# Attention from raw turned x and centred weights, with s2 spread from diagonal blocks

### What does this kernel compute?

```python
# x: (B=16, N=512, D=128), adj: (512, 512); four residual stages
def _layernorm(x): return (x - mean(x, -1)) / sqrt(var(x, -1) + 1e-5)
def gat(h, adj, W, a):
    Wh = h @ W
    s1, s2 = Wh @ a[:128, 0], Wh @ a[128:, 0]
    e = s1[:, :, None] + s2[:, None, :]
    e = where(e >= 0, e, 0.2 * e)
    e = where(adj == 0, -inf, e)
    return softmax(e, -1) @ Wh
x = x + gat(_layernorm(x), adj, W, a)      # the change acts here
x = x + mamba2_block(_layernorm(x), ...)
x = x + graph_ode(_layernorm(x), adj, alpha, ...)   # 8 Euler steps with a Laplacian of adj
x = x + experts(_layernorm(x), ...)
```

### What was edited?

The host hands over x in two layouts, one as it stands in SBUF and one turned. Setup centres the weights (each column of W and of W a less its mean over the 128 features), so that raw turned x times these weights, scaled by the reciprocal deviation as it leaves PSUM, is Wh, s1 and s2. The normalizing on GpSimd, the turns and the copies of turned x go. s2 is a 130th column of the product. For the first three batches it is spread by fp32 products of a broadcast column with the identity. For the others GpSimd splits it in a high and a low fp32r half and multiplies the identity by both (8 blocks of 128 by 128), and TensorE sums these with two fp32r products of ones. Setup is smaller: x and turned x are loaded as they are needed, and the Laplacian, the mask, the statistics of the first batches and the output weights are made in the attention block. The products of L with own rows are eight halves in the loop, where they were one whole power in setup and six halves.

```diff
@@ setup
+                load_xt(sp, m, IN, 0)
+                load_x(sp, m, IN, 0)
+                load_x(sp, m, IN, 1)
+                load_xt(sp, m, IN, 1)
                 for t in range(T):
-                    sp.dma_start(ADJ[:, t, :], IN["adj"][t * P:(t + 1) * P, :]).then_inc(S(f"adj_loaded{t}"), 16)
+                    sp.dma_start(m.NEGM[:, t, :], IN["adj"][t * P:(t + 1) * P, :]).then_inc(m.adj_loaded, 16)
+                load_x(sp, m, IN, 2)
+                load_xt(sp, m, IN, 2)
+                load_x(sp, m, IN, 3)
...
+                dve.scalar_tensor_tensor(out=m.WEXT[:, :], in0=b_small[:, 256:386], scalar=-1.0 / P, in1=WRAW[:, :],
+                                         op0=ALU.mult, op1=ALU.add)
@@ attention, gpsimd
-                def norm(b):
-                    wait(pool, S("h_turned"), b - 1)
-                    wait(pool, S("x_rstd"), 2 * (b - m.FIRST + 1))
-                    for t in range(T):
-                        q = b * T + t
-                        pool.tensor_scalar(H[b % 2][:, t, :], m.X[:, q * P:(q + 1) * P], m.NMEAN[:, q:q + 1],
-                                           m.RSTD[:, q:q + 1], ALU.add, ALU.mult).then_inc(S("h_ready"), 1)
+                def diagonal_s2(b):
+                    u, column = b % 2, WH[b % RING][:, :, 129]
+                    pool.wait_ge(S("wh_ready0"), b + 1)
+                    pool.wait_ge(S("wh_ready1"), b + 1)
+                    wait(pool, S("s2_ready"), b - 1)
+                    pool.tensor_scalar(HL[u][:, 0, :], column, 1.0, None, ALU.mult).then_inc(S("s2_high"), 1)
+                    pool.wait_ge(S("s2_high"), b - 2)
+                    pool.tensor_tensor(HL[u][:, 1, :], column, HL[u][:, 0, :].bitcast(F32), ALU.subtract).then_inc(S("s2_low"), 1)
+                    pool.wait_ge(S("s2_low"), b - 2)
+                    halves = HL[u][:, :, :].bitcast(F32).rearrange("p k t -> p (k t)")
+                    pool.tensor_tensor(DG[u][:, :, :], m.IDENT[:, :].unsqueeze(1).broadcast_to([P, 2 * T, P]),
+                                       halves.unsqueeze(2).broadcast_to([P, 2 * T, P]), ALU.mult).then_inc(S("s2_diagonal"), 1)
...
                 for b in range(B + 2):
                     if 2 <= b <= B:
                         make_rstd(pool, m, S("stats1_kept"), b - 2).then_inc(S("rstd1"), 1)
-                    if 1 <= b and b + 4 < B:
-                        norm(b + 4)
-                    if m.FIRST <= b + 5 < B:
+                    if b + 3 < B:
+                        diagonal_s2(b + 3)
+                    if b + 5 < B:
                         x_rstd(b + 5)
                     if 2 <= b:
                         add_bias(b - 2)
@@ attention, vector
-                    dve.tensor_copy(WH[b % RING][:, 0:2, :], b_wh[0][:, 0:260].rearrange("p (t n) -> p t n", t=2)[:, :, 0:129])\
+                    dve.tensor_tensor(WH[b % RING][:, 0:2, :], b_wh[0][:, 0:260].rearrange("p (t n) -> p t n", t=2),
+                                      m.RSTD[:, b * T:b * T + 2].unsqueeze(2).broadcast_to([P, 2, 130]), ALU.mult)\
                        .then_inc(S("wh_ready0"), 1)
...
+                x_stats(0)
+                x_stats(1)
+                keep_wh(0)
+                for t in range(T):
+                    laplacian(t)
+                keep_wh(1)
+                x_stats(2)
+                keep_wh(2)
+                no_edges()
+                for t in range(T):
+                    diagonal(t)
+                dve.wait_ge(S("mask_known"), 1)
+                x_stats(3)
+                keep_wh(3)
+                mask(0, range(T))
+                tops(0)
+                out_weights()
+                mask(1, range(T))
+                tops(1)
+                x_stats(4)
@@ attention, tensor
                 def project(b):
-                    u = b % 2
-                    pe.wait_ge(S("ht_ready"), b + 1)
-                    wait(pe, S("masked"), b * T)
-                    pe.matmul(b_s2[:, :], m.WA2B[:, :], HTS[u][:, :], start=True, stop=True).then_inc(S("s2_ready"), 1)
+                    pe.wait_ge(m.xt_loaded[b % 4], 16 * (b // 4 + 1))
                     wait(pe, S("wh_ready0"), b)
                     wait(pe, S("wh_ready1"), b)
                     for t in range(T):
                         at = 130 * (t % 2)
-                        mm = pe.matmul(b_wh[t // 2][:, at:at + 129], HTS[u][:, t * P:(t + 1) * P], m.WEXT[:, :],
+                        mm = pe.matmul(b_wh[t // 2][:, at:at + 130], m.XT[b % 4][:, t * P:(t + 1) * P], m.WEXT[:, :],
                                        start=True, stop=True)
                     mm.then_inc(S("wh_product"), 1)
+
+                def spread_s2(b):
+                    wait(pe, S("masked"), b * T)
+                    if first_batches(b):
...
+                    else:
+                        pe.wait_ge(S("s2_diagonal"), b - 2)
+                        pe.wait_ge(S("ones_r"), 1)
+                        for k in range(2):
+                            mm = pe.matmul(b_s2[:, :], ONESR[:, :], DG[b % 2][:, k * T:(k + 1) * T, :], start=(k == 0), stop=(k == 1))
+                    mm.then_inc(S("s2_ready"), 1)
...
                 for b in range(B + 3):
                     if b < B:
                         turn(b, 0)
                         turn(b, 1)
+                    if b + 4 < B:
+                        project(b + 4)
                     if 3 <= b:
                         step_products(b - 3)
...
-                    if b + 3 < B:
-                        transposes(b + 3)
-                    if b < B:
                         turn(b, 3)
                         mix(b, 2)
                     if b + 3 < B:
-                        project(b + 3)
+                        spread_s2(b + 3)
@@ attention, scalar
-                    act.activation(WH[b % RING][:, 2:4, :], b_wh[1][:, 0:260].rearrange("p (t n) -> p t n", t=2)[:, :, 0:129], ACT.Copy)\
-                       .then_inc(S("wh_ready1"), 1)
+                    for t in (2, 3):
+                        q, at = b * T + t, 130 * (t - 2)
+                        mm = act.activation(WH[b % RING][:, t, :], b_wh[1][:, at:at + 130], ACT.Identity, scale=m.RSTD[:, q:q + 1])
+                    mm.then_inc(S("wh_ready1"), 1)
```

More of the change, by code:

```diff
@@ L153, in load_later, with load_x, load_xt @@
             later.append((rows[32 * c + 2:32 * c + 2 + 2 * HEADS, T * P:], IN["seg_right"]))
-    for dst, src in later:
-        sp.dma_start(dst, src).then_inc(m.later_loaded, 16)
-    sp.wait_ge(m.later_loaded, 16 * len(later))
+    return later
+def load_x(sp, m, IN, b):
+    sp.dma_start(m.X[:, b * N:(b + 1) * N], IN["x_rows"][b]).then_inc(m.x_loaded[b // 2], 16)
+def load_xt(sp, m, IN, b):
+    sp.dma_start(m.XT[b % 4][:, :], IN["x_turned"][b]).then_inc(m.xt_loaded[b % 4], 16)
 def setup(nc, m, IN):
@@ L220, in _ @@
                 pool.tensor_scalar(m.BELOWR[:, :], m.GT[:, :], NEG, None, ALU.mult)
[L222 to L228, removed]
@@ L230, in _ @@
             @block.scalar
             def _(act):
+                for dst, src in ((W0[:, :], IN["L0_gnn_W"]), (A12[:, :], IN["L0_gnn_a"].rearrange("(k p) o -> p (k o)", k=2))):
+                    act.dma_start(dst, src).then_inc(S("weights_loaded"), 16)
                 act.dma_start(AL[:, :], IN["L1_gnn_alpha_train"].rearrange("(t p) -> p t", p=P)).then_inc(S("alpha_loaded"), 16)
[L233 to L247, removed]
+                for dst, src in ((m.WO[:, :, :], IN["L0_ffn_W_out"].rearrange("(g p) n -> p g n", p=P)),
+                                 (m.WL[:, :], IN["L0_ffn_W_lin"]),
+                                 (m.NW[:, :], IN["L0_ffn_norm_w"].rearrange("(g p) -> p g", p=P))):
+                    act.dma_start(dst, src).then_inc(m.out_w_loaded, 16)
@@ L254, in _ @@
             @block.tensor
             def _(pe):
-                def own_power(k):
-                    for t in range(T):
[L259 to L267, removed]
@@ L269, in _ @@
-                pe.wait_ge(S("masks"), 3)
[L270 to L283, removed]
+                pe.wait_ge(S("masks"), 3)
+                pe.wait_ge(S("weights_loaded"), 16 * 2)
+                pe.transpose(b_turn[:, 0:128], W0[:, :], m.IDENT[:, :]).then_inc(S("turned"), 1)
@@ L285, in _ @@
+                pe.wait_ge(S("turned_copied"), 1)
+                pe.matmul(b_small[:, 0:2], WT[:, :], A12[:, :], start=True, stop=True).then_inc(S("small_products"), 1)
+                pe.wait_ge(S("w_raw"), 2)
+                pe.matmul(b_small[:, 256:386], m.ONES[:, :], WRAW[:, :], start=True, stop=True).then_inc(S("w_sums"), 1)
             @block.vector
             def _(dve):
+                dve.wait_ge(S("weights_loaded"), 16 * 2)
+                dve.tensor_copy(WRAW[:, 0:128], W0[:, :]).then_inc(S("w_raw"), 1)
@@ L288, in _ @@
+                dve.wait_ge(S("small_products"), 1)
+                dve.tensor_copy(WRAW[:, 128:130], b_small[:, 0:2]).then_inc(S("w_raw"), 1)
+                dve.wait_ge(S("w_sums"), 1)
```

(163 more changed lines are left out.)

83 lines of the change are left out of this document (27 added, 56 removed).

### Where does the old version spend its time?

How to read it: one execution, slowest core, us unless ns; L and a number is a source line. 1 busy time by engine, 2 the same in 40 slices (tenths; PEclk the granted TensorE clock), 3 DMA queues, 4 the chain that set the end, 5 groups by cost and what they waited for, 6 DMA issues and landing times. The chain is left out here.

```text
span 677.9 us, 15536 instructions; the slowest of 8 cores (668.8 to 677.9 us)
## 1 busy us (share of the span) xinstructions
PE 603.0 (89%) x4823; PEld 482.3 (71%) x4823; DVE 525.8 (78%) x1534; ACT 459.3 (68%) x944; POOL 415.4 (61%) x585
## 2 busy tenths in 40 slices
PE   1769999999875889999999999999997989977984
PEld 1558898888874667777777777778763667876662
DVE  4446988897877678999999999999977658534896
ACT  0179888888837888888888898988853223305572
POOL 2623545543241478999999999999995723212453
PEclk9989999999987899999999999999997979998799
DMA  7830000000000000000000000000000000000001
GB/s 183 204 84 1 1 2 2 2 2 1 1 1 18 13 11 12 11 11 12 12 12 12 12 11 12 12 11 13 9 1 2 0 1 1 1 0 1 0 1 31
DMA packets 21297, 12.35 MB, mean 18 GB/s; under 512 B 5048, under 2 KB 19360, under 8 KB 21216
## 3 DMA queue, kind: packets, MB, share of 16 engines
q1 hardware_dynamic: 19584, 11.10, 6.6%
q10 hardware_dynamic: 1632, 0.27, 0.2%
HBM read 8.47 MB, written 0.79 MB: 14 GB/s over the span
## 5 line engine op out<-in xcount | busy, mean ns | idle before, releaser
L1264 DVE SCALAR_TENSOR_TENSOR mb_conv<-mb_b_proj,conv_w,mb_conv 128x511 f32<-128x511 f32 (+1 forms) x141 | 104.3, 744 | 6.5 <-ACT mb_conv L1045 3.9
L583 PE MATMUL gat_b_o<-gat_wh,gat_probs_t 128*128 128x128 f32 x512 | 71.1, 283 | 6.5 <-ACT gat_probs_t L675 6.5
L583 PEld LDWEIGHTS gat_b_o<-gat_wh,gat_probs_t 128*128 128x128 f32 x512 | 64.1, 196 | 8.3 <-ACT gat_probs_t L675 7.8
L1214 POOL TENSOR_TENSOR mb_y_gated<-mb_y,mb_z 128x256 f32<-128x256 f32 x64 | 47.8, 746 | 16.0 <-DVE mb_y L1311 16.0
L1276 DVE TENSOR_TENSOR mb_seg_exp<-mb_seg_exp,mb_xh 128x512 f32<-128x512 f32 x64 | 52.5, 821 | 4.2 <-ACT mb_seg_exp L1078 4.2
L1185 POOL TENSOR_TENSOR mb_xdt<-mb_xh,dt 128x256 f32<-128x256 f32 x64 | 45.8, 716 | 16.1 <-ACT mb_xh L1090 16.1
L1189 POOL TENSOR_TENSOR mb_xd<-mb_xh,d_wide 128x256 f32<-128x256 f32 x64 | 53.3, 833 | 0.0
L933 PEld LDWEIGHTS mb_b_y<-mb_xdt,mb_seg_exp 128*64 128x64 f32 x1024 | 40.4, 137 | 17.2 <-issue 15.6
L1078 ACT ACTIVATE mb_seg_exp<-mb_b_seg 128x512 f32<-128x512 f32 x64 | 38.5, 602 | 18.8 <-PE mb_b_seg L897 18.6
L933 PE MATMUL mb_b_y<-mb_xdt,mb_seg_exp 128*64 128x64 f32 x1024 | 50.1, 228 | 0.0
L1861 POOL TENSOR_TENSOR ex_hw<-ex_r,router_wide 128x512 f32<-128x512 f32 x16 | 26.3, 1643 | 35.5 <-ACT ex_r L1973 21.5
(11 more groups left out here) (340 smaller groups left out, 1955.9 us busy)
## 6 DMA issues: line engine op xcount, KB each, us to landing
X<-in_x SPq DMA_DIRECT2D x16, 256.0 KB, 5.9
mb_ct<-mb_xbc SPq DMA_DIRECT2D x16, 128.0 KB, 2.2
seg_rows_in<-cum_rows SPq DMA_DIRECT2D x128, 2.0 KB
adj<-in_adj SPq DMA_DIRECT2D x4, 256.0 KB, 6.3
w<-in_L_ffn_W SPq DMA_DIRECT2D x2, 512.0 KB
seg_rows_in<-cum_rows SPq DMA_DIRECT2D x64, 4.0 KB
w<-in_L_ffn_Wo SPq DMA_DIRECT2D x1, 512.0 KB
out<-ex_out SPq DMA_DIRECT2D x2, 256.0 KB, 2.3
```

The source lines that it names most:

```text
L583: mm = pe.matmul(b_o[u][:, t * P:(t + 1) * P], PT[t % 2][:, s, :], WH[b % RING][:, s, 0:128], start=(s == 0), stop=(s == T - 1))
L1214: pool.tensor_tensor(YG[q % 2][:, 0:INNER], Y[q % 2][:, :], ZS[b % 2][:, c, :], ALU.mult).then_inc(S("y_ready"), 1)
L1264: op = dve.scalar_tensor_tensor(out=dst, in0=bank_of(b, k)[:, 0:N - back], scalar=m.CW[:, g, 3 - back:4 - back], in1=dst, op0=ALU.mult, op ...
```

### How long did it take before?

| what | value |
|---|---|
| time, median of 3 | 679.69 us (678.85 to 681.36) |
| the profiled execution | 679.65 us, span of its slowest core 677.9 us |
| busy in the span | PE 603.0, DVE 525.8, ACT 459.3, POOL 415.4 us |
| busy in 100 to 110 us | PE 9.62, DVE 8.28, ACT 9.13, POOL 5.26 us |
| busy in 0 to 30 us | PE 11.94, DVE 12.13, ACT 3.29, POOL 14.55 us |
| first and last masking of s2 on VectorE | 31.3 and 178.6 us |

### What happened to the run time?

Run time went down by 0.84%.

The changed kernel took 674.25 us (median of 5, 672.6 at the lowest), the kernel before 679.97 us beside it. The ratio is 0.9916, with a 95% interval of 0.9894 to 0.9938: 5.7 us less, where 20 were forecast. Ratios are of fast runs alone: a run in which the cores of one die had a lower clock and took some per cent longer, as the changed kernel's highest (705.12 us), is left out of them.

What follows compares the result with a forecast made beforehand. The prediction took TensorE, nearly always busy, to bound the loop. From 679.7 us it took 8 us for the start and 12 us for the loop, giving 659.7, say 660 us, with a range of 650 to 671.

Steps and rivals of the forecast that it cites:

- The start: Before the loop: first s2 read near 27 us instead of 31.29, the loop starting about 8 us sooner.
- The loop: Attention batches: less TensorE work saves 16 us less 3 for own rows, 13 us, counted as 12.
- 1.0 us a batch: TensorE in the loop: 0.6 us from dropped turns plus 0.4 us from s2 passes, 16 us in all.
- VectorE's room: VectorE in the loop: room for no more than 1.2 us a batch, from 15.5 us waiting for turned probabilities.
- The rival that was named: GpSimd's diagonal arrives late, holding TensorE 2.5 us in 13 batches: near 692 us; milder, 667 us. Chance of slower 0.05.
- After attention: Behind attention, which reads only the sum over x: time saved earlier should reach the end nearly whole.

### Why was the prediction wrong?

The main cause of the small gain: the change placed the projection on TensorE between the turned probabilities and the step products, inside a round of waits that sets the period (VectorE normalizes x, TensorE turns it and then probabilities, VectorE copies these, masks, updates x and normalizes again). That made every steady batch 10.45 us long, where the batches without products of the core's own rows of L had taken 9.55 us and those with them 10.55. A steady batch is one of batches 3 to 12, where the pipeline is full. With the projection alone moved a batch earlier and late in TensorE's order, the kernel took 666.98 us instead of 674.25.

- **The start.** It was said that the loop would begin 8 us sooner. The first masking came at 25.9 us, better than the 27 that was said, but the first turned probabilities were copied 5.3 us sooner (median of the cores), 2.7 less. Two things in the trace stand behind that: TensorE spreads s2 of batches 1 and 2 ahead of the first turn, each time after VectorE has read the one s2 bank (waits of 6.09 and 2.62 us), and the clock was at half speed from about 25 to 38 us. The three batches after that gave another 4.8 us, all of it in the first: on the slowest core that took 14.19 us before, with the clock at half for 6.8 us and a wait of TensorE of 3.75 us for the first copied probabilities in it, and 7.92 us in the changed kernel, with no such wait. The clock is only a part: on the two cores of the kernel before that had no half clock in it, that batch took 11.40 us. Up to batch 3 the lead is 10 us, more than the 8 that were said; that the second batch would wait less was said, but it was within the 8 and had no figure of its own, and part of it is the clock. That the start misses and the lead up to batch 3 still passes 8 us is partly luck.
- **The loop.** It was said that TensorE, nearly always busy, sets the period, that it loses 1.0 us a batch, and that 12 us come off. The work did fall: TensorE was busy 27.1 of 30 us between 80 and 110 us, with 29.0 before. The time did not follow. From batch 3 to 12 the changed kernel took 3.1 us more. The step that failed is the one from busy to bound. In the kernel before, the turn of normalized x followed VectorE's normalizing by 0.51 us in a batch without own rows, as closely as ever in the changed kernel: these batches hung on the round TensorE - VectorE - TensorE of 9.55 us although TensorE showed hardly a pause, its own work ending at the same moment. Less TensorE work could shorten only the batches with own rows, and with the projection late it did: 10.55 to 9.71 us in five batches and to 8.82 in the sixth, 9.55 and 9.55 in the others, 5.8 us over the nine, where 1.0 us a batch would be 9. In that kernel batches 0 to 15 together took 12.7 us less than before (134.7 for 147.4), near the 12 that were said, but 5.1 of them lie in batches 0 to 3, as told under the start, and 1.8 behind batch 12. The 1.0 us was also too large in itself: the 0.6 us for the turns of x is busy time that overlaps its neighbours, and from start to start they held TensorE 0.44 us, the s2 products 0.86 us and then 0.54, so 0.76 us a batch. And it was counted for 16 batches, though the turns of three stand ahead of the loop and only 13 have single passes.
- **The order.** The diff moves the projection ahead of the step products, and the prediction gave that no price. Against the kernel with the projection late it cost 0.90 us in a steady batch without own rows (10.45 for 9.55) and 0.74 us in one with them (10.45 for 9.71). The 3.1 us by which batches 3 to 12 are longer than in the kernel before add up so, on the slowest core: three batches without own rows 0.90 us longer (+2.7), five with them 0.10 shorter (-0.5), the last of the stretch, in which VectorE has no more statistics of x to make, 0.85 shorter, and 1.8 us from 3.4 us of half clock.
- **VectorE's room.** It was said to be 1.2 us a batch, from its wait for turned probabilities. Most of that wait was a part of the round and no room: it is 0.79 us a batch in the changed kernel and 0.79 to 0.95 with the projection late, where VectorE's copy waits for probabilities that TensorE turns only behind normalized x. VectorE's weighted copy cost 0.43 us against 0.42, as expected.
- **The rival that was named.** GpSimd's diagonal was to take 2.5 us and might hold TensorE. It took 1.90 us, and TensorE's products with these diagonal blocks show no idle time ahead of them. It didn't come about.
- **After attention.** The code is the same. By the medians of the cores it took 476.0 us before and 477.3 us in the changed kernel, with 4.3 us more at the half clock after 580 us (23.8 for 19.5). So 8.1 us were won up to the end of attention (the last batch's normalizing, 198.8 to 190.7), and 7.5 us were left in the spans, 5.7 in the timed medians. With the projection late attention ended 17.9 us sooner than in the kernel before (180.95 for 198.8), and 6.2 us of it went again behind attention (482.2 us for 476.0), with 6.8 us more at the half clock up to 240 us (23.9 for 17.1).

The Trainium skill says in "Perfetto Trace Analysis", section Identifying the Most-Contended Engine, that the busy share of matmuls is not a good measure of how close one is to the roofline, as pipelined matmuls look smaller in a trace. The traces here show the share misleading in another way: TensorE was busy 29.0 of 30 us in the kernel before, and 0.76 us less work left the batches without own rows at 9.55 us once the projection was out of the way. The section Optimization Strategy says to look for the gaps on the engine, and for what is waited on behind them; here that finds the 2.00 us ahead of the turn and leads round to the projection.

### What carries over to other kernels?

Before work is taken from the busiest engine of a pipelined loop, follow one item round the engines until it returns to where it began: if each step starts as its releaser ends (here TensorE's turn starts 0.49 us after the start of a normalized tile that takes 0.34), that round is the period, and only what lies on it counts. An engine's busy share can be full at the same time. A product made for a later batch belongs where its engine would else wait for another one, and a whole turn ahead of its reader: in the kernel that took 666.98 us VectorE's weighted copy stayed where it was and no longer waited. Swapping the product with its neighbour, with the reader in the same turn, only moved the wait from one VectorE instruction to the next (0.78 us ahead of dt, then 0.88 us ahead of the copy), at 676.22 us.

### What did the runs show of the hardware?

TensorE's clock fell to half (1.2 GHz) in the middle of a loop in which TensorE was 90% busy (27.1 of 30 us between 80 and 110 us). In the changed kernel TensorE's pause at 68.7 to 70.8 us was followed by this (PE busy, PEld, DVE, ACT, POOL, granted clock, DMA share, GB/s):

```profile
68.00:72.00 4.00, 1.91 (x13) 1.21 (x12) 3.93 (x23) 1.58 (x5) 1.54 (x2) 1.00 0.01 3
72.00:76.00 4.00, 4.00 (x23) 3.93 (x21) 1.43 (x8) 3.04 (x7) 3.73 (x5) 0.57 0.00 2
```

It came on all eight cores of the changed kernel between 55 and 178 us (3.4 us of it on six cores, 6.8 on two), on all eight with step products and projection swapped (3.4 to 17.1 us), on seven of eight with s2 spread by fp32 products in every batch, and it set in on no core of the kernel before or of the two variants with the projection late. The first three are those in which TensorE pauses for 1.6 to 2 us in each batch without own rows. On the slowest core of the changed kernel it cost about 1.8 us (two batches of 11.58 and 11.08 us in place of 10.45 each). More of it is what goes with the swapped order's 2 us over the changed kernel, at a round only 0.08 us longer. Each core of these three kernels has three such pauses there (1.57 to 2.10 us), 72 in all. Each of the 36 falls of the clock came 0.2 to 1.8 us after the end of one of them, and the other 36 pauses brought none (10 of 24 did in the changed kernel, 14 with the two swapped, 12 with the fp32 products). What tells them apart stays open. The Trainium skill, "TensorE: Matmul & The Clock Gate", section What's actually happening, has it that the throttled state is the default and activity releases it; the rows agree in so far as it stayed at 2.4 GHz there in the kernels whose TensorE had no such pause, and between 55 and 178 us fell only behind pauses, here 1.6 us after one.
